# Two-layer cross-attention on one core: inputs laid out by the host, new unit tables, and a split that VectorE does two units after its piece

## The chip, the cores and the metric

The kernel runs on one core of a Trainium2 chip. The metric is device time in microseconds (us) of one execution, the median over several runs.

## The reference, cut to what matters

`x` is (8, 256, 256), `ctx_2048` is (8, 1601, 256), all float32; 16 heads of 16 features. The second layer repeats the attention over the same, un-normed context with its own weights and biases, and adds an MLP of width 1024.

```python
# layer 0
a = layer_norm(ctx, ln_gamma, ln_beta)
Q = heads(x @ Wq.T); K = heads(a @ Wk.T); V = heads(a @ Wv.T)
attn = softmax(where(mask, Q @ K.T * 0.25, -inf))
x = x + tanh(gate) * (merge(attn @ V) @ Wo.T)
# layer 1
h = layer_norm(x, ln1_w, ln1_b)
q = heads(h @ q_w + q_b); k = heads(ctx @ k_w + k_b); v = heads(ctx @ v_w + v_b)
h2 = merge(softmax(masked(q @ k.T * 0.25)) @ v) @ cproj_w + cproj_b + x
y = gelu(layer_norm(h2, ln2_w, ln2_b) @ fc_w + fc_b) @ proj_w + proj_b
out = h2 + y
```

## The kernel before, in words

The program is written out in full, engine by engine, with semaphores. The eight batches of two layers make sixteen attentions, one after the other. The code calls them blocks and numbers them 0, 1, then six times 2 and 3, then 14 and 15; before them stands a start (block -1), after them an end (block 16). `ORDER` says what each block does beside its own attention. `prep` 0 makes the keys, queries and values with which the next block does layer 0 (blocks -1, 0, 2); `prep` 1 makes those of layer 1 (blocks 1, 3, 14). `post` 0 ends layer 0 of the attention before it, `post` 1 ends layer 1 with its MLP (blocks 3, 15, 16).

A block is 52 units: 4 groups of 4 heads by 13 tiles of 128 context rows. In a unit TensorE does the transposed scores of 4 heads (`scores`, into `p_sc`, two halves), one or two chunks of the scores once more in plain orientation for the row maxima of a later group (`chunk`, into `p_mx`, two buffers), a step of one piece of other work (`do_piece`, into the one bank `p_misc`), and the weighing of the unit before (`weigh`, into `p_acc`). ScalarE takes the exponentials (`exps`). VectorE reduces each chunk to maxima (`reduce_chunk`). `DOUBLES` names the units with two chunks; the 16 chunks of a group end some units before the group's first score.

The maximum of a row goes into the matmul itself. The keys and queries are cut into three bf16 parts (`kst`, `qst`), and three more rows of `qst` hold minus the maximum in three bf16 parts. So a group's first `scores` waits on `max_in`: VectorE cuts the maxima (`split_maxima`), the piece `MX` turns them on TensorE (L1493), VectorE copies them out of `p_misc` (L1159), and `maxima_move` on SyncE's queue (SP) writes them to DRAM (L589), waits for that write, and reads them back into `qst` (L592).

The piece tables in `AT` say at which unit a piece ends: `T` (turning 2 context tiles by TensorE transposes, evicted by ScalarE into `ctxt`), `K` (512 keys of 128 features), `Q`, `V`, `XT` and `HT` (turning x and the normed hidden state), `C` (taking the column means out of layer 0's weights), `WO` (output projection), `FC` and `PJ` (the MLP). Those of `STEPS` take 2 or 3 units, one step each. A piece waits until the one before it has left `p_misc` (`misc_saved`).

A `K` or `Q` piece of unit u is then split. ScalarE saves it to `rest` (L905, L909), GpSimd casts the high part (L754), VectorE subtracts and casts the middle part in the visit of unit u + 1 (L1171, L1173; `split = blk.at.get(u - 1)`), GpSimd makes the low part (L756), and SP stores all three parts (`split_out`, L565, L556). `rest` and `parts` have two buffers each, so GpSimd's cast waits until the store of the piece before last has landed. SP does everything in the order of the code: at `FETCH_AT` (units 24, 37, 41) it fetches 4 heads' keys and queries for the next block (`fetch_keys`, `fetch_queries`, 13 DMAs), the fourth lot at the start of the block.

In blocks 0 and 2 the context that they prepare is in `ctxn`. The 7 `T` pieces at units 0 to 8 turn it into `ctxt`, SP stores that to DRAM (`store_turned`), and GpSimd multiplies it by 1/std, spread over all partitions, back into `ctxn` (`scale_turned`, L810); layer 0 takes its keys and values from there, and layer 1, one block later, from `ctxt` loaded again (`load_turned`). Block 1 turns batch 0's context once more. In blocks 1 and 3 SP loads a new context (`ctx_load`, from unit 15), VectorE takes its statistics (units 31 to 44), GpSimd the inverse root, SP stores it as a column of 4-byte words (`store_rstd`, unit 47, L615 and L617) and reads it back for all partitions (`spread_rstd`, unit 51, 800 KB). The last block 3 has no next context and does none of this.

The start loads the raw weights, turns them on TensorE, folds scale, gamma and beta in, norms and turns batch 0's context, makes keys, queries and values, and reduces the first 22 chunks. `pair_output_rows` moves rows of the output weights within SBUF in block 0 (L541, 8 DMAs at unit 20 on SP).

Of the kernel before, what the change touches and what calls it, by code (L numbers as in the profile page):

```python
# [22 lines left out]
F32 = mybir.dt.float32  # L23
# [12 lines left out]
HG = 4  # L36
# [18 lines left out]
DOUBLES = ({1, 3, 11, 15, 19, 23, 26, 31, 36, 41, 44, 50},  # L55
           {1, 3, 10, 12, 19, 23, 25, 27, 35, 41, 43, 50})
# [7 lines left out]
MAXIMA_AT = {9: ("MX", 1), 22: ("MX", 2), 35: ("MX", 3), 48: ("MX", 4)}  # L64
STEPS = {"K": 2, "V": 2, "Q": 2, "FC": 2, "PJ": 3}
SHORT = (("K", 0, 3), ("K", 1, 3), ("V", 6))

# [5 lines left out]
def tiles_at(kind, *units):  # L73
# [17 lines left out]
    15: {5: ("WO", 0), 6: ("WO", 1), 10: ("HT",), **tiles_at("FC", 12, 19, 26, 33), **tiles_at("PJ", 42, 45)},
# [25 lines left out]
class Block:  # L117
# [1449 lines left out]
```

## Time and profile before

| | |
|---|---|
| median of 3 runs | 1896.81 us (1894.07 to 1901.24) |
| the profiled execution's own time | 1885.57 us |
| its span | 1883.8 us |
| start, to the first score of block 0 | 93.2 us |
| the 16 blocks, 93.2 to 1848.7 us | 1755.5 us |
| end, after the last block | 35 us |
| busy: TensorE, VectorE, ScalarE, GpSimd | 92%, 70%, 65%, 26% of the span |

The profiled execution took some 11 us less than the median of the runs. Block boundaries are the first score matmul of a block's unit 0: 93.2, 203.1, 320.1, ... 768.0 (third block 2), 869.4 (third block 3), 989.3, ... 1542.1 (last block 3), 1657.0 (block 14), 1761.3 (block 15). In the timeline a row is one instruction or some equal ones in a run; the brackets at its end give the engine's idle time before it and what ended it. SPq is SP's queue of DMA issues. "remote" and "issue" are waits that the profile ties to no instruction of this kernel.

### The profile page before, as it was taken

How to read it: one execution, taken by the hardware profiler on the slowest of the kernel's cores; microseconds unless marked ns; L12 is line 12 of the kernel's file. 1: busy time of each engine (PE TensorE's matmuls, PEld its weight loads, DVE VectorE, ACT ScalarE, POOL GpSimd, SP SyncE). 2: the span in 40 equal slices, each digit the busy share in tenths (PEclk: the TensorE clock that was granted, in tenths of full speed). 3: DMA queues.
4: the chain of work that ended last, by engine and by line, in shares of the span. 5: the costliest groups of instructions: out<-in, count | busy, mean ns of one | idle time of the engine just before them, and what ended most of it. 6: DMA issues, size and time to landing. Idle time of an engine off the chain costs nothing.

```text
span 1883.8 us, 81832 instructions
## 1 busy us (share of the span) xinstructions
PE 1740.3 (92%) x36614; PEld 1141.9 (61%) x36614; DVE 1327.5 (70%) x2252; ACT 1228.7 (65%) x2238; POOL 495.3 (26%) x609
## 2 busy tenths in 40 slices
PE   6599998999999999999999999999999999998996
PEld 4256655676665756566565665657666575665653
DVE  5576776777768777677667777677776777686752
ACT  3066765776766766677756777567666676676773
POOL 3231021313423042321423124230332304211130
PEclk8799998999999999999999999999999999999998
DMA  8654344252433524343333523425344351433200
GB/s 205 97 144 110 94 129 112 86 148 77 115 95 119 149 80 106 106 134 100 102 81 116 150 75 103 118 87 149 84 109 116 95 149 46 110 91 100 68 4 13
DMA packets 169234, 196.45 MB, mean 104 GB/s; under 512 B 51194, under 2 KB 128731, under 8 KB 168883
## 3 DMA queue, kind: packets, MB, share of 16 engines
q1 hardware_dynamic: 166387, 188.12, 37.6%
q8 instruction: 287, 4.70, 1.1%
q10 hardware_dynamic: 2144, 2.90, 0.7%
q14 instruction: 64, 0.52, 0.1%
q0 software_dynamic: 352, 0.20, 0.1%
HBM read 131.20 MB, written 59.68 MB: 101 GB/s over the span
## 4 chain that ended last, share of the span: by engine, by line
PE 66%; DVE 10%; DMA 10%; issue 5%; POOL 4%; ACT 3%; SPq 2%; POOLq 0%; ACTq 0%
PE p_misc L1352 21%; PE p_sc L1352 15%; PE p_acc L1405 14%; PE p_mx L1352 14%; DMA scr_max<-max_rows 6%; DVE maxes L1081 5%; DMA qst<-scr_max 2%; PE p_misc L1429 2%; DVE rest L1171 1%; POOL parts L756 1%; DMA scr_k<-parts 1%; PE p_misc L1462 1%; POOL parts L754 1%; ACT prob L986 1%; SPq L599 1%
## 5 line engine op out<-in xcount | busy, mean ns | idle before, releaser
L1081 DVE TENSOR_REDUCE maxes<-p_mx 128x1 f32<-128x802 f32 x1024 | 989.6, 986 | 383.4 <-PE p_mx L1352 364.1
L986 ACT ACTIVATE prob<-p_sc 128x512 f32<-128x512 f32 (+1 forms) x1664 | 959.5, 598 | 430.9 <-PE p_sc L1352 384.1
L1352 PE MATMUL p_sc<-qst,kst 100*32 100x256 bf16 x13056 | 715.6, 274 | 48.6 <-DMA qst<-scr_max 43.3
L1352 PE MATMUL p_mx<-kst,qst 97*32 97x401 bf16 x8192 | 583.7, 339 | 29.3 <-DVE maxes L1081 13.3
L1352 PEld LDWEIGHTS p_sc<-qst,kst 100*32 100x32 bf16 x13056 | 417.7, 98 | 303.1 <-issue 56.7
L1405 PE MATMUL p_acc<-prob,vals 128*17 128x256 f32 x6656 | 550.3, 382 | 0.3 <-ACT prob L986 0.3
L1405 PEld LDWEIGHTS p_acc<-prob,vals 128*17 128x17 f32 x6656 | 211.4, 97 | 180.1 <-issue 78.0
L1352 PEld LDWEIGHTS p_mx<-kst,qst 97*32 97x32 bf16 x8192 | 256.7, 97 | 59.7 <-DVE maxes L1081 33.9
L756 POOL TENSOR_TENSOR parts<-rest,parts 128x512 bf16<-128x512 f32 (+1 forms) x139 | 136.1, 979 | 221.0 <-DVE parts L1173 209.4
L789 POOL TENSOR_TENSOR o_pair<-o_tr,o_rec 128x128 f32<-128x128 f32 x64 | 25.7, 402 | 506.3 <-DVE o_rec L1110 506.3
L1352 PE MATMUL p_misc<-wv,ctxt 128*32 128x256 f32 (+1 forms) x1632 | 117.5, 385 | 7.4 <-DVE max_rows L1159 6.2
L1352 PE MATMUL p_misc<-ctxt,wk 128*32 128x512 f32 (+1 forms) x1056 | 114.5, 502 | 0.6
L754 POOL CAST parts<-rest 128x512 bf16<-128x512 f32 (+1 forms) x135 | 71.2, 528 | 156.4 <-ACT rest L905 128.9
L1352 PE MATMUL p_misc<-ctxn,wk 128*32 128x512 f32 (+1 forms) x896 | 98.0, 513 | 4.9 <-DVE max_rows L1159 3.4
L810 POOL TENSOR_TENSOR ctxn<-ctxt,g_t 128x512 f32<-128x512 f32 (+1 forms) x49 | 56.8, 1164 | 165.7 <-ACT ctxt L893 79.4
L1352 PE MATMUL p_misc<-wv,ctxn 128*32 128x256 f32 (+1 forms) x1428 | 97.0, 378 | 0.0
L1171 DVE TENSOR_TENSOR rest<-rest,parts 128x512 f32<-128x512 f32 (+1 forms) x135 | 77.4, 573 | 24.5 <-POOL parts L754 24.5
L905 ACT ACTIVATE rest<-p_misc,cols 128x512 f32<-128x512 f32 x120 | 71.1, 593 | 31.9 <-PE p_misc L1352 31.9
L938 ACT ACTIVATE vals<-p_misc 128x512 f32<-128x512 f32 (+1 forms) x105 | 59.6, 567 | 27.3 <-PE p_misc L1352 27.3
L1352 PEld LDWEIGHTS p_misc<-wv,ctxt 128*32 128x32 f32 (+1 forms) x1632 | 54.7, 109 | 33.2 <-DVE max_rows L1159 10.9
L1107 DVE STREAM_TRANSPOSE o_tr<-o_raw 128x256 f32<-128x256 f32 x64 | 28.5, 445 | 60.1 <-ACT o_raw L994 59.7
L1352 PE MATMUL p_misc<-x_t,wfc 128*32 128x256 f32 x960 | 68.3, 385 | 1.1 <-ACT x_t L951 1.1
(166 smaller groups left out, 1185.6 us busy)
## 6 DMA issues: line engine op xcount, KB each, us to landing
kst<-scr_k SPq DMA_DIRECT2D x384, 200.1 KB
scr_k<-parts SPq DMA_DIRECT2D x94, 384.0 KB, 3.2
ctxn<-in_ctx_dram SPq DMA_DIRECT2D x36, 384.0 KB
qst<-scr_q SPq DMA_DIRECT2D x378, 32.0 KB, 2.9
scr_ctxt<-ctxt SPq DMA_DIRECT2D x28, 384.0 KB, 4.2
ctxt<-scr_ctxt SPq DMA_DIRECT2D x28, 384.0 KB, 5.1
scr_q<-parts SPq DMA_DIRECT2D x15, 384.0 KB, 2.7
g_t<-scr_rstd SPq DMA_DIRECT2D x7, 800.5 KB, 4.7
```

The source lines that it names most:

```text
L754: pool.tensor_copy(ps[:, 0, 0:w], left[:, 0:w]).then_inc(high_ready, 1)
L756: pool.tensor_tensor(ps[:, 2, 0:w], left[:, 0:w], ps[:, 1, 0:w], ALU.subtract).then_inc(low_ready, 1)
L810: pool.tensor_tensor(ctxs[:, js, :, 0:w], ctxt[:, js, :, 0:w], rstd_bc[:, P * js.start:P * js.start + w * nj].rearrange("p (j s) -> p j s" ...
L905: ins = act.activation(left[:, 0:w], res[:, 0:w], ACT.Identity, bias=kbias[blk.prep][:, piece[1]:piece[1] + 1])
L938: act.activation(dst[0:rows, js, :, 0:DH], res[0:rows, 0:D * nj].rearrange("p (j h d) -> p j h d", j=nj, h=H), ACT.Copy).then_inc(misc_sav ...
L986: act.activation(prob[0:rows, u % 2, 2 * half:2 * half + 2, :].rearrange("p h t -> p (h t)"), p_sc[0:rows, half, :], ACT.Exp).then_inc(exp ...
L1081: dve.tensor_reduce(maxes[:, c:c + 1], p_mx[:, c % 2, :, 0:CW], AX.XY, ALU.max).then_inc(chunk_done, 1)
L1107: dve.transpose(o_tr[:, :], o_raw[:, :]).then_inc(den_step, 1)
L1171: dve.tensor_tensor(left[:, 0:w], left[:, 0:w], ps[:, 0, 0:w], ALU.subtract).then_inc(rest_ready, 1)
L1352: ins = mm(into[r0:r1, :], weights[:, r0:r1], moving, start=start, stop=stop)
L1405: ins = mm(p_acc[32 * q:32 * q + VW, 0:T], vals[par][0:rows, j, h, :], prob[0:rows, u % 2, q, :], start=(j == 0), stop=(j == NT - 1))
L1429: ins = nc.tensor.transpose(res[:, o:o + r], ctxn[0:r, j, P * c:P * c + P], ident[0:r, 0:r])
```

## The change

The host hands over some inputs with their axes laid out anew: the context also turned (`ctx_turned`, feature by row), x also turned (`x_turned`), the weights transposed and split as TensorE needs them, the output weights with heads in pairs, all feature vectors as one array of columns, and the value weights in an order that `value_slot` undoes. No arithmetic moves to the host. With that:

- All `T` pieces go, the `XT` pieces of layer 0, and their evictions; the `C` piece moves into the start. `store_turned` and its DRAM copy go. `load_turned` reads the turned input, also in block 0 for block 1. A new `load_scaled` (blocks 1 and 3, units 39 to 47, 5 DMAs of in all 1.7 MB) puts the next context turned into `ctxn` once its statistics are done; `scale_turned` works there in place, in units 0 to 6. `load_x_turned` loads `y` at unit 3 of blocks 0 and 2.
- Start: the turning and saving of weights, the padded rows, the moved value bias and `pair_output_rows` go. `Q` stands first and `C` second; batch 0's context comes turned and is scaled in place by rows of 1/std that a product of `mean_mat` with diagonal tiles spreads into `p_mx`. ScalarE issues its nine loads at once, SP the context plain and then turned.
- Tables: `MX` one unit earlier (8, 21, 34, 47), new `DOUBLES` and `AT`, context loads from unit 5, statistics from unit 18, `store_rstd` at unit 40, `spread_rstd` at 47. `V` 0 of block 3 is done whole in unit 7.
- VectorE splits a `K` or `Q` piece in the visit of unit u + 2.

```diff
-DOUBLES = ({1, 3, 11, 15, 19, 23, 26, 31, 36, 41, 44, 50},
-           {1, 3, 10, 12, 19, 23, 25, 27, 35, 41, 43, 50})
+DOUBLES = ({1, 3, 11, 14, 18, 24, 27, 31, 37, 40, 43, 51},
+           {1, 3, 8, 13, 16, 21, 27, 30, 34, 37, 40, 49})
-MAXIMA_AT = {9: ("MX", 1), 22: ("MX", 2), 35: ("MX", 3), 48: ("MX", 4)}
+MAXIMA_AT = {8: ("MX", 1), 21: ("MX", 2), 34: ("MX", 3), 47: ("MX", 4)}
-    2: {5: ("WO", 0), 7: ("WO", 1), 16: ("XT",), 19: ("Q",),
-        **tiles_at("T", 0, 1, 2, 3, 4, 6, 8), **k_at(11, 13, 15, 17, 21, 24, 27, 29),
-        **tiles_at("V", 31, 34, 37, 40, 43, 46, 47)},
-    3: {4: ("XT",), 5: ("WO", 0), 6: ("WO", 1), 10: ("HT",), 15: ("Q",), **k_at(1, 3, 8, 13, 17, 21, 28, 29),
-        **tiles_at("FC", 12, 19, 26, 33), **tiles_at("V", 24, 31, 37, 39, 47, 50, 34), **tiles_at("PJ", 42, 45)},
+    1: {5: ("WO", 0), 7: ("WO", 1), 16: ("XT",), 20: ("Q",), **k_at(2, 4, 10, 11, 23, 26, 29, 30),
+        **tiles_at("V", 33, 36, 39, 42, 45, 49, 50)},
+    2: {5: ("WO", 0), 7: ("WO", 1), 20: ("Q",), **k_at(10, 13, 16, 17, 23, 26, 29, 30),
+        **tiles_at("V", 33, 36, 39, 42, 45, 49, 50)},
+    3: {4: ("XT",), 5: ("WO", 0), 6: ("WO", 1), 11: ("HT",), 16: ("Q",), **k_at(1, 3, 10, 14, 18, 23, 25, 28),
+        **tiles_at("FC", 13, 20, 27, 33), **tiles_at("V", 7, 30, 36, 38, 49, 51, 31), **tiles_at("PJ", 42, 45)},
-STATS_AT = {31: 0, 32: 1, 34: 2, 36: 3, 38: 4, 40: 5, 44: 6}
+STATS_AT = {18: 0, 20: 1, 22: 2, 25: 3, 28: 4, 32: 5, 36: 6}
+SCALE_AT = {k: k for k in range(7)}
-CTX_LOAD_AT = 15
+CTX_LOAD_AT = 5
 TURNED_LOAD_AT = 26
+SCALED_LOAD_AT = 39
+RSTD_OUT_AT = 40
+RSTD_IN_AT = 47
-FIRST = ([("XT",)] + [("T", k) for k in range(7)] + [("K", 0, c) for c in range(4)]
-         + [("Q",), ("K", 1, 0), ("K", 1, 1), ("K", 1, 2), ("S",), ("K", 1, 3), ("MX", NG)])
+FIRST = ([("Q",), ("C",)] + [("K", 0, c) for c in range(4)]
+         + [("K", 1, 0), ("K", 1, 1), ("K", 1, 2), ("S",), ("K", 1, 3), ("MX", NG)])
...
+            def load_scaled(b, k):
+                if k == 0:
+                    hold(sp, ctx_stats, b + 1)
+                js = turned_part(k)
+                sp.dma_start(ctxs[:, js, :, :], ctx_turned[b, :, js, :, :]).then_inc(scaled_in, 16)
...
-                pool.wait_ge(misc_saved, blk.misc(("T", k)) + 1)
+                    pool.wait_ge(scaled_in, 16 * (CTX_PARTS + 1) * blk.prep_b)
-                pool.tensor_tensor(ctxs[:, js, :, 0:w], ctxt[:, js, :, 0:w],
+                pool.tensor_tensor(ctxs[:, js, :, 0:w], ctxs[:, js, :, 0:w],
...
-                    split = blk.at.get(u - 1) if blk.attends else piece
+                    split = blk.at.get(u - 2) if blk.attends else piece
...
-                    if blk.n0 == 0 and u == 20:
-                        pair_output_rows()
...
+            act.dma_start(wq[0], wq0).then_inc(wq_in, 16)
+            act.dma_start(cols[:, 0:26], vectors).then_inc(vectors_in, 16)
+            act.dma_start(wk[0], wk0).then_inc(wkv_in, 16)
+            act.dma_start(wv[0], wv0).then_inc(wkv_in, 16)
             act.dma_start(mask_u, mask).then_inc(mask_in, 16)
...
+            act.dma_start(wo[:, :, :, :], w_out).then_inc(loaded, 16)
+            act.dma_start(w1[:, :, :, :], wqkv1).then_inc(loaded, 16)
+            act.dma_start(wfc[:, :, :], w_fc).then_inc(loaded, 16)
+            act.dma_start(wpj[:, :, :], w_pj).then_inc(loaded, 16)
...
+            def spread_first_rstd():
+                dve.wait_ge(const_made, 3)
+                dve.wait_ge(ctx_rstd, 1)
+                for j in range(NT):
+                    dve.tensor_scalar(diag[:, P * j:P * j + P], ident[:, :], rstd[:, j:j + 1], float(D),
+                                      ALU.mult, ALU.mult).then_inc(diag_made, 1)
+            def scale_first(k):
+                ...
+                dve.tensor_tensor(ctxt[:, js[0]:js[-1] + 1, :, :], ctxt[:, js[0]:js[-1] + 1, :, :],
+                                  p_mx[:, a // 2, a % 2, o:o + P * nj].rearrange("p (j s) -> p j s", j=nj
+                                                                                 ).unsqueeze(2).broadcast_to([P, nj, CH, P]),
+                                  ALU.mult).then_inc(first_scaled, 1)
```

## Rows read from the trace of the kernel before

**Rows 1.** The page's parts 1 and 4: busy time by engine, and the chain by engine.

```profile
PE 1740.3 (92%) x36614; PEld 1141.9 (61%) x36614; DVE 1327.5 (70%) x2252; ACT 1228.7 (65%) x2238; POOL 495.3 (26%) x609
PE 66%; DVE 10%; DMA 10%; issue 5%; POOL 4%; ACT 3%; SPq 2%; POOLq 0%; ACTq 0%
```

**Rows 2.** Stretch, us, busy by engine (a block 2, block 3, last block 3), clock, DMA, GB/s.

```profile
768.00:869.40 101.40, 99.46 (x2178) 67.26 (x2179) 78.05 (x125) 74.14 (x134) 25.09 (x32) 1.00 0.45 131
869.40:989.30 119.90, 112.24 (x2419) 73.63 (x2416) 86.25 (x153) 78.50 (x146) 39.27 (x44) 1.00 0.36 92
1542.10:1657.00 114.90, 110.10 (x2416) 73.77 (x2412) 80.95 (x127) 78.42 (x146) 36.60 (x42) 1.00 0.31 81
```

**Rows 3.** The same, units 0 to 9 of a block 2 and of block 14.

```profile
768.00:787.60 19.60, 19.40 (x401) 12.73 (x402) 14.40 (x23) 15.43 (x29) 8.43 (x8) 1.00 0.44 126
1657.00:1672.70 15.70, 15.16 (x376) 11.11 (x373) 13.78 (x23) 11.79 (x22) 0.40 (x1) 1.00 0.68 194
```

**Rows 4.** Groups by line: context transposes of the blocks.

```profile
L1429 PE MATMUL p_misc<-ident,ctxn 128*128 128x128 f32 (+1 forms) x216 | 38.0, 299 | 3.7 <-issue 2.1 <-DVE x L1203 1.2 <-DVE wv L1164 0.3
```

**Rows 5.** Timeline of the first block 1: a turning piece that waits.

```profile
216.66 0.97 PE L1429 MATMUL p_misc<-ident,ctxn 128*128 128x128 f32 x4 [2.08 <-issue]
```

**Rows 6.** Waits of TensorE in the blocks: total us, times, longest.

```profile
PE p_sc L1352 <- DMA qst<-scr_max: 43.3, 29, 6.6
PE p_misc L1352 <- DVE max_rows L1159: 10.2, 23, 0.8
PE p_misc L1462 <- DVE max_rows L1159: 8.8, 7, 1.3
```

**Rows 7.** Waits of the whole run: VectorE's split behind GpSimd.

```profile
DVE rest L1171 <- POOL parts L754: 24.5, 22, 6.3
```

**Rows 8.** Timeline, units 9 to 13 of a block 3: the maxima's way.

```profile
892.40 0.20 DVE L1159 COPY max_rows<-p_misc 24x128 bf16<-24x128 bf16 x1
894.20 0.41 SPq L589 DMA_DIRECT2D scr_max<-max_rows  x1
898.53 0.25 SPq L592 DMA_DIRECT2D qst<-scr_max  x1
900.07 0.40 PE L1352 MATMUL p_sc<-qst,kst 100*32 100x256 bf16 x8 [1.69 <-DMA qst<-scr_max]
```

**Rows 9.** Timeline, units 22 to 26 of a block 2: the same way.

```profile
816.25 0.20 DVE L1159 COPY max_rows<-p_misc 24x128 bf16<-24x128 bf16 x1
818.05 1.06 SPq L589 DMA_DIRECT2D scr_max<-max_rows  x1
822.27 0.40 PE L1352 MATMUL p_sc<-qst,kst 100*32 100x256 bf16 x8 [0.98 <-DMA qst<-scr_max]
```

**Rows 10.** Timeline, end of a block 3: the store of 1/std.

```profile
756.07 0.39 SPq L615 DMA_DIRECT2D scr_rstd<-rstd  x1
765.96 3.84 DVE L1081 TENSOR_REDUCE maxes<-p_mx 128x1 f32<-128x802 f32 x4 [5.65 <-remote]
```

**Rows 11.** Timeline of block 0, units 21 to 26.

```profile
142.86 5.51 SPq L541 DMA_DIRECT2D wo<-wo  x8
153.29 0.62 PE L1352 MATMUL p_sc<-qst,kst 100*32 100x256 bf16 x8 [4.01 <-DMA qst<-scr_max]
```

**Rows 12.** Timeline of block 14, units 31 to 33.

```profile
1723.46 0.23 DVE L1171 TENSOR_TENSOR rest<-rest,parts 128x65 f32<-128x65 f32 x1 [6.31 <-POOL parts L754]
1724.88 0.87 PE L1352 MATMUL p_mx<-kst,qst 97*32 97x401 bf16 x8 [4.56 <-DVE maxes L1081]
```

**Rows 13.** The chain of the start: start us, us, what.

```profile
22.33 0.95 DVE ctxn L1231 x2
29.63 1.92 PE p_sc L1352 x16
42.44 6.60 DMA scr_q<-o_t
52.35 5.29 DMA kst<-scr_mask
```

More of the change, by code:

```diff
@@ L482, in fetch_queries @@
             hs = slice(HG * k, HG * k + HG)
-            for buf in range(2):
-                hold(engine, parts_out[buf], 16 * blk.uses_through(4 if k < 2 else 8, buf))
+            if blk.n0 < 0 and k == 0:
+                hold(engine, parts_out[0], 16)
+            else:
+                for buf in range(2):
+                    hold(engine, parts_out[buf], 16 * blk.uses_through(4 if k < 2 else 8, buf))
             m = k // 2
@@ L504, in _ @@
                 ctx_load(sp, 0, k)
-            with nc.allow_non_contiguous_dma(reason="feature vectors as columns, once"):
-                for dst, src in ((c_g0, gamma0), (c_b0, beta0)):
-                    sp.dma_start(dst, src.rearrange("(c p) -> p c", p=P)).then_inc(raw_loaded, 16)
+            for k in range(CTX_PARTS + 1):
+                js = turned_part(k)
+                sp.dma_start(ctxt[:, js, :, :], ctx_turned[0, :, js, :, :]).then_inc(turned_in, 16)
+            with nc.allow_non_contiguous_dma(reason="rows of ones, once"):
                 sp.dma_start(xin[0][:, :, :], x[0].rearrange("(p t) d -> p t d", t=TT)).then_inc(x_in, 16)
@@ L647, in visit @@
                         split_out(blk, piece)
-                    if blk.n0 in (0, 2) and piece == ("T", NT // 2):
-                        for k in range(CTX_PARTS + 1):
-                            store_turned(blk, k)
+                    if blk.n0 in (0, 2) and u == 3:
+                        load_x_turned(blk)
                     if piece == ("WO", 1) and blk.post == 0 and blk.prep == 0:
@@ L791, in output @@
                                    ).then_inc(o_scaled, 1)
-            def move_value_bias():
-                pool.wait_ge(bias_saved, 3)
-                with nc.allow_non_contiguous_dma(reason="a vector from columns, a bias spread over rows, once"):
-                    pool.dma_start(scr_vb.rearrange("(c p) -> p c", p=P), cols[:, 39:41]).then_inc(vb_moved, 16)
-                    pool.wait_ge(vb_moved, 16)
-                    for q in range(HG):
-                        pool.dma_start(vb_pad[0][32 * q:32 * q + DH, :],
-                                       scr_vb.rearrange("(g q d) -> q d g", q=HG, d=DH)[q]).then_inc(vb_moved, 16)
             def scale_turned(blk, k):
@@ L1224, in visit @@
             def visit(blk):
-                if not blk.attends and blk.prep == 0:
+                if blk.n0 < 0:
+                    fold_queries()
                     ctx_stat_tiles(blk, range(NT))
@@ L1271, in visit @@
                         do_piece(blk, piece)
-                    if blk.n0 < 0 and piece == ("Q",):
+                    if blk.n0 < 0 and piece == ("C",):
+                        spread_first_rstd()
+                        for k in range(NT // 2 + 1):
+                            scale_first(k)
+                    if blk.n0 < 0 and piece == ("K", 0, 3):
                         ctx_stat_tiles(make_block(0, 0), range(NT))
```

429 lines of the change are left out of this document (193 added, 236 removed).

## The prediction

> **What bounds the kernel now.** I read the page first: TensorE is busy for 92% of the span and carries 66% of the chain that ends last; VectorE and ScalarE stand at 70% and 65% [rows 1]. Then the stretches, one block each: in a block 2 TensorE is busy for 99.5 of 101.4 us, in a block 3 for 112.2 of 119.9 [rows 2]. So inside the blocks the time is TensorE's work, in order, plus some holes. A piece of work taken off TensorE shortens its unit at once, as long as VectorE (78 of those 101.4 us) keeps up. Third, the waits of TensorE, for the holes: the largest is a group's first score behind the maxima's way through DRAM, 43.3 us in 29 waits; two more, 10.2 and 8.8 us, are pieces that wait until VectorE has copied the maxima out of the bank [rows 6]. The timeline then shows the holes that come once or once a loop [rows 5, 8 to 12]. Outside the blocks lie the start (93.2 us) and the end (35 us); the end is not touched.
>
> **The change, part by part.** All terms are against the profiled execution's own 1885.57 us (1883.8 us of span and 1.8 around it). The median of the runs is 11.2 us more, and I carry that over.
>
> *Turning work.* The 216 transposes of context tiles in the blocks take 38.0 us [rows 4], 0.176 each. They stand on the path: units 0 to 9 take 19.60 us in a block 2, and 15.70 us in block 14, which has the same doubles, the same two output pieces and no turning [rows 3]. The difference, 3.9 us, is less than a set's 26 x 0.176 = 4.6 because VectorE then limits (13.78 of 15.70 us). I take 3.9 for block 0 and the six blocks 2, and 4.6 for block 1, whose turning lay beside other pieces: 27.3 + 4.6 = 31.9. Seven turnings of x (blocks 0 and 2) go at 4 x 0.176 = 0.7 each: 4.9. Together **36.8 us**; the ends are 31 (the blocks at VectorE's limit throughout) and 43 (all 38.0 and 4.9). The piece C leaves block 0 for the start; I count it nowhere. The evictions on ScalarE and the stores of the turned context go too, off the path. In their place SP issues as many loads: 5 from the turned context in blocks 1 and 3, none of which TensorE waits for before unit 9 of the next block.
>
> The Trainium skill (TensorE: Matmul & The Clock Gate, Part 4: PE-mode transpose) gives about 275 ns for a 128x128 transpose inside a kernel. By that the 216 and the 28 would be worth 67 us. The row decides: four in a run overlap, and cost 0.176 each.
>
> *Holes that come once.* In block 0 eight DMA issues of output rows, 5.51 us, stand on SP before the maxima, and the score waits 4.01 us [rows 11]; the clock then falls to its lower level for some us: **6** (4 to 7). In block 1 a turning piece waits 2.08 us for the last one's eviction, which waits for the stores [rows 5]: **3** with the unit after it (2 to 4).
>
> *Maxima one unit earlier.* Of the 43.3 us, 4.0 are block 0's and 6.6 the longest, which is the stop of the next paragraph; 32.7 are left. In a block 3 the copy ends at 892.6, SP issues at 894.2, the read-back at 898.5, and the score waits 1.69 us [rows 8]: a unit of 1.2 to 2.1 us covers that. In blocks of `prep` 0 and in 14 the second maxima don't gain. There SP stands in the store of the queries: the copy is done at 816.45, the issue comes at 818.05, and the score waits 0.98 [rows 9]. Q ends a unit later now (20) and its split two visits later, so SP frees at about the same unit, 24. Block 1 has Q at 20 as well. Nine such blocks keep 9 us; 24 can go, I take **20** (10 to 30).
>
> *The copy.* Of the 19.0 us behind the copy [rows 6] I take 12 back: in the visit of units 8, 21 and 34 no split stands before the copy any more, and HT ends 3 units after the maxima instead of one. Against it, TensorE now turns the maxima in the unit after the last chunk. Where that unit holds no piece (46, before the turning in 47), a reduction and five small steps of VectorE last longer than the unit, by some 0.6 us; 15 such blocks are 9 us. Net **3** (-9 to 12).
>
> *Split two visits later.* VectorE stood 24.5 us behind GpSimd's cast [rows 7]. TensorE felt it where both chunk buffers were full: in block 14 VectorE stood 6.31 us and TensorE 4.56 [rows 12]. I take **6**, that hole and what the clock lost on it. What is queued behind the wait: the store on SP comes a unit later, and `fetch_keys` of unit 24 now goes ahead of the store of the sixth key piece (unit 26) and fills SP until about unit 31; GpSimd's cast of the eighth (unit 30) waits for that store. It is a short one (65 columns), so I let it cost nothing; the lower end is a hole of 4.56 us in every block with that table (rival 4).
>
> *Store of 1/std.* After it every engine stands: VectorE 5.65 us, `remote` [rows 10]. The last block 3, without it, takes 114.9 instead of 119.9 [rows 2]. The store moves from unit 47 to 40, where nothing covers it better: **0** (-18 to 10).
>
> *Start.* Gone from the chain: the 6.60 us of the query store, and SP's six query issues no longer stand before the keys [rows 13]. New before the first keys: 13 diagonal tiles and scaling in place. The trace shows neither; by VectorE's 0.475 for a 128x256 step [rows 13] a diagonal is between half and all of that, 3.1 to 6.2 us, and the two scalings before the first key piece are 1 to 2 us. They replace 7.3 us from norming to the first key matmul (22.33 to 29.63) [rows 13]. The folds and the mask now stand beside GpSimd's root. I take **5** (-10 to 12).
>
> Sum: 36.8 + 6 + 3 + 20 + 3 + 6 + 0 + 5 = 79.8. The profiled execution comes to 1806 us, the median to 1896.8 - 79.8 = **1817 us**.
>
> **The rivals.**
> 1. *VectorE becomes the bound.* It needs 78 us of work in a block 2 [rows 2], and that block is to shrink to some 95. If the light units (0 to 8, 46 to 51) run at VectorE's pace and the waits behind it grow by as much as the transposes save in half of them, 18 us of the 36.8 and the 3 of the copy go: 1838. For it: 13.78 busy of 15.70 us [rows 3]. Against it: the new doubles leave most light units single.
> 2. *The loads at the start collide.* ScalarE issues 3.1 MB of later weights at once, beside SP's two contexts of 1.7 MB. At the 194 GB/s of [rows 3] that is 16 us; if it goes ahead of the contexts, the start loses 10 us instead of gaining 5: 1832. The Trainium skill (DMA: Bandwidth & Descriptors, Issuing engines are not separate DMA queues) says that all issuers' transfers share the same 16 engines and interleave, which speaks for it; no run here shows these loads side by side.
> 3. *The waits go altogether.* The nine blocks' maxima, the 9 us at unit 46 and the 4 that I held back, and 5 more of the waits behind the splits: 27 us, 1790.
> 4. *Slower: SP comes too late.* The later split holds SP in `split_out`, the cast waits for a store, VectorE for the cast, TensorE for VectorE, at 4.56 us each time [rows 12]. Once in each of the 14 blocks that split, it costs 64 us: 1881. It needs 18 such holes to eat the 80 us; twice in each block it is 1945. Against it: with the old tables that happened once in 14 blocks, and the cast now has a unit more.
> 5. *The stop after the store grows* because the scaled loads and a fetch now lie beside it: 8 us instead of 5 in six blocks, 1835.
>
> **How the numbers follow.** Forecast 0.50; VectorE 0.16; start 0.12; waits gone 0.14; SP too late 0.05, of which 0.03 end slower and 0.02 level; the stop 0.03. The range 1775 to 1860 takes in the first three rivals and the ends of the unknown costs; most of what it leaves out is the slow side of rival 4. About 0.5% (9.5 us) is what a measurement of this kernel can tell from no change. Faster 0.95, same 0.02, slower 0.03.
>
> **What would show it.** Right: units 0 to 9 of a block 2 near 15.7 us, a block 2 near 95 and a block 3 near 113; no score that waits for `qst<-scr_max` into units 13, 39 and 52, still about 1 us into unit 26 in blocks 2; a stop of 4 to 5 us near unit 43 of blocks 1 and 3; the first score near 88 us. Wrong: VectorE's idle time in a block 2 near nothing, a start above 93 us, or rows of L1171 behind L754 in most blocks.

## The result and the profile after

The change makes the kernel slower: 1921.98 us median (1918.88 to 1932.71, 4 runs) against 1898.98 us (1894.07 to 1901.24, 4 runs), a ratio of 1.0113 with a 95% interval of 1.0084 to 1.0141. The forecast was 1817 us (1775 to 1860), so 105 us are missing. The profiled execution took 1919.66 us (span 1917.9).

The page of the kernel after, parts 1 and 4, answers to [rows 1]:

```profile
PE 1729.4 (90%) x36352; PEld 1100.4 (57%) x36352; DVE 1311.9 (68%) x2256; ACT 1182.7 (62%) x2162; POOL 488.0 (25%) x599
PE 57%; DVE 13%; issue 10%; POOL 7%; SPq 5%; DMA 5%; ACT 4%; POOLq 0%; ACTq 0%
```

Less of the chain is TensorE's (57% after 66%), more is VectorE's, GpSimd's and "issue". The work went, and waits came. The same in stretches, a block 2, a block 3, the last block 3 and units 0 to 9 of a block 2, against [rows 2, 3] (columns as there):

```profile
784.40:887.10 102.70, 97.13 (x2149) 62.92 (x2145) 76.17 (x123) 70.41 (x126) 25.04 (x32) 0.98 0.42 109
887.10:1014.90 127.80, 115.43 (x2415) 75.05 (x2411) 85.55 (x154) 77.10 (x146) 40.35 (x45) 0.97 0.46 105
1580.40:1696.30 115.90, 111.08 (x2419) 75.45 (x2412) 80.45 (x128) 77.13 (x146) 36.46 (x42) 1.00 0.31 80
784.40:799.00 14.60, 14.27 (x352) 10.03 (x348) 12.58 (x21) 11.21 (x20) 8.36 (x8) 1.00 0.48 119
```

Units 0 to 9 of a block 2 fell from 19.60 to 14.60 us, further than the 15.70 forecast; yet the whole block is 102.7 us and not 95, and a block 3 is 127.8 and not 113. TensorE's waits in the blocks, against [rows 6]:

```profile
PE p_misc L1447 <- DVE max_parts L1069: 39.1, 33, 3.7
PE p_sc L1318 <- DMA qst<-scr_max: 24.8, 11, 12.5
PE p_mx L1318 <- DVE maxes L1053: 11.8, 11, 1.7
PE p_misc L1318 <- POOL g_t L759: 9.1, 5, 1.8
PE p_misc L1318 <- DVE max_rows L1131: 6.3, 23, 0.3
```

The score's wait for the maxima's way fell from 43.3 to 24.8 us, as meant. Of these, 3.4 and 12.5 us are block 0's first score, which ends the start; inside the blocks the wait fell from 40 to 12.3 us. In its place stands a wait that was small in the kernel before: the turning of the maxima (L1447, L1493 before) behind VectorE's last step on them, 39.1 us in 33 waits. The same wait before:

```profile
PE p_misc L1493 <- DVE max_parts L1097: 3.3, 2, 2.2
```

By unit, the 39.1 us are 10.0 at unit 47 (14 waits), 18.0 at unit 34 (10 waits), 9.3 at unit 21 of blocks 0 and 2 (7 waits) and 1.9 at unit 8.

Two places show where blocks grew; blocks 3 also got new holes of about 2 us each at units 22, 32 and 40, which e6 and e10 take up again. First unit 43 of a block 3, timeline of the kernel after, against [rows 10]; and the stretch after it:

```profile
980.88 0.43 SPq L601 DMA_DIRECT2D scr_rstd<-rstd  x1
981.35 0.68 SPq L603 DMA_DIRECT2D scr_rstd<-rstd  x1
982.53 6.00 SPq L559 DMA_DIRECT2D kst<-scr_k  x6
993.51 0.42 DVE L1193 SCALAR_TENSOR_TENSOR y<-p_misc,hid 128x256 f32<-128x256 f32 x1 [6.75 <-remote]
993.70 1.27 ACT L936 ACTIVATE prob<-p_sc 128x512 f32<-128x512 f32 x2 [6.84 <-remote]
```

```profile
984.00:994.00 10.00, 5.29 (x105) 3.51 (x96) 1.73 (x4) 1.57 (x4) 0.00 (x0) 0.92 0.75 32
```

Behind the store of 1/std the DMA engines are 75% busy and move 32 GB/s, and ScalarE and VectorE stand almost 7 us, released by nothing of their own ("remote"). In the kernel before it was 5.65 us for VectorE [rows 10].

Second, units 24 to 35 of a block 2, timeline of the kernel after, against [rows 12]:

```profile
834.85 0.38 SPq L546 DMA_DIRECT2D scr_k<-parts  x1
835.34 3.86 SPq L559 DMA_DIRECT2D kst<-scr_k  x6
839.98 4.84 SPq L489 DMA_DIRECT2D qst<-scr_q  x6
844.93 0.53 SPq L546 DMA_DIRECT2D scr_k<-parts  x1
849.42 0.24 POOL L733 CAST parts<-rest 128x65 bf16<-128x65 f32 x1 [1.55 <-DMA scr_k<-parts]
849.70 0.23 DVE L1143 TENSOR_TENSOR rest<-rest,parts 128x65 f32<-128x65 f32 x1 [2.17 <-POOL parts L733]
852.22 0.22 PE L1447 MATMUL p_misc<-ident_h,max_parts 128*24 128x128 bf16 x1 [2.59 <-DVE max_parts L1069]
```

This is the chain that rival 4 described: the sixth piece's store (844.93) stands behind the fetch, the eighth's cast waits for it, VectorE for the cast and TensorE for VectorE, 2.59 us.

### The profile page after: what moved, and what is told of

It reads as the page before. It is cut to its first block, busy times and chain, and to the rows that moved or that the text cites. A ratio compares the mean times of both kernels' runs of the same rounds, so it can differ in the third digit from the quotient of the medians.

```text
span 1917.9 us, 81213 instructions
## 1 busy us (share of the span) xinstructions
PE 1729.4 (90%) x36352; PEld 1100.4 (57%) x36352; DVE 1311.9 (68%) x2256; ACT 1182.7 (62%) x2162; POOL 488.0 (25%) x599
## 4 chain that ended last, share of the span: by engine, by line
PE 57%; DVE 13%; issue 10%; POOL 7%; SPq 5%; DMA 5%; ACT 4%; POOLq 0%; ACTq 0%
PE p_misc L1318 20%; PE p_acc L1371 12%; PE p_sc L1318 12%; PE p_mx L1318 12%; DVE maxes L1053 7%; SPq L559 2%; POOL parts L735 2%; SPq L489 2%; DMA scr_k<-parts 2%; ACT prob L936 1%; DMA scr_max<-max_rows 1%; ACT rest L859 1%; POOL parts L733 1%; DMA scr_ones<-max_parts 1%; DVE rest L1143 1%
## 5 line engine op out<-in xcount | busy, mean ns | idle before, releaser
L1318 PE MATMUL p_sc<-qst,kst 100*32 100x256 bf16 x13056 | 724.2, 275 | 36.3 <-DMA qst<-scr_max 24.8
L1371 PE MATMUL p_acc<-prob,vals 128*17 128x256 f32 x6656 | 559.7, 384 | 4.7 <-issue 4.4
L1318 PEld LDWEIGHTS p_mx<-kst,qst 97*32 97x32 bf16 x8192 | 247.6, 97 | 76.8 <-DVE maxes L1053 49.2
L1318 PE MATMUL p_misc<-ctxt,w 128*32 128x512 f32 (+1 forms) x1056 | 114.5, 512 | 9.7 <-ACT z L911 5.3
L1318 PE MATMUL p_misc<-w,ctxt 128*32 128x256 f32 (+1 forms) x1632 | 113.7, 380 | 2.7 <-DVE max_rows L1131 2.2
L779 POOL TENSOR_TENSOR ctxn<-ctxn,g_t 128x512 f32<-128x512 f32 (+1 forms) x49 | 55.7, 1167 | 226.4 <-DMA g_t<-scr_rstd 226.4
L1318 PE MATMUL p_misc<-w,ctxn 128*32 128x256 f32 (+1 forms) x1428 | 101.1, 389 | 0.0
L1318 PE MATMUL p_misc<-ctxn,w 128*32 128x512 f32 (+1 forms) x896 | 99.8, 512 | 0.0
L1318 PE MATMUL p_misc<-wpj,g_t 128*32 128x256 f32 x896 | 68.3, 407 | 17.0 <-POOL g_t L759 9.1
L892 ACT ACTIVATE vals<-p_misc 128x512 f32<-128x512 f32 (+1 forms) x105 | 59.5, 566 | 35.9 <-PE p_misc L1318 35.6
L1318 PEld LDWEIGHTS p_misc<-w,ctxt 128*32 128x32 f32 (+1 forms) x1632 | 54.6, 108 | 27.4 <-DVE max_rows L1131 4.4
```

The costliest lines, as they stand in the source:

```text
L779: pool.tensor_tensor(ctxs[:, js, :, 0:w], ctxs[:, js, :, 0:w], rstd_bc[:, P * js.start:P * js.start + w * nj].rearrange("p (j s) -> p j s" ...
L892: act.activation(dst[0:rows, js, :, 0:DH], res[0:rows, 0:D * nj].rearrange("p (j h d) -> p j h d", j=nj, h=H), ACT.Copy).then_inc(misc_sav ...
L1318: ins = mm(into[r0:r1, :], weights[:, r0:r1], moving, start=start, stop=stop)
L1371: ins = mm(p_acc[32 * q:32 * q + VW, 0:T], vals[par][0:rows, j, value_slot(h), :], prob[0:rows, u % 2, q, :], start=(j == 0), stop=(j == N ...
```

## The experiments

All ratios are against the kernel before, measured beside each version on the same chip; 0.01 is about 19 us, and the brackets are 95% intervals. A **hole** below is a unit's length, first score to first score, less 0.87 us for scores and weighing, 0.345 for each chunk and its piece's matmuls, as units without a wait have them. By that estimate the kernel before has some 1597 us of work in its blocks and 158 of holes, the one after some 1551 and 232.

**e1 to e3: the store of 1/std.** e1 puts this into the kernel after, e2 into the one before (and reads it back through a view); e3 moves the store of single numbers back.

```
-    sp.dma_start(scr_rstd[0:FULL].rearrange("(j p) -> p j", p=P), rstd[:, 0:NT - 1])
-    sp.dma_start(scr_rstd[FULL:S].unsqueeze(1), rstd[0:LAST, NT - 1:NT])
+    sp.dma_start(scr_rstd.rearrange("(p j) -> p j", j=NT), rstd[:, :])
...
e3:  RSTD_OUT_AT = 40 -> 47,  RSTD_IN_AT = 47 -> 51
```

> The kernel after, with 1/std of the context rows stored as 128 rows of 13 numbers in a row (52 bytes) instead of 1601 single numbers, and read back through a view; units, order and amounts as they were. Theory 1: the single-number store is the stop of units 40 to 47 of five blocks of kind 3 (some 10 us each) and of 8 us in block 1, so about 55 us go: 1922 - 55 = 1867 us (1855 to 1880), blocks of kind 3 near 117 us. Rival: the stop comes of what is issued there as well, the load of the context and the key and query fetch of unit 41, and any store has to wait behind them: less than 10 us go, 1912 us or more, blocks of kind 3 stay near 127 us.

> The kernel before, with the same edit of the store alone. Theory 1: the store stopped the engines there too, for 4 to 5 us in five blocks and in block 1: 1899 - 24 = 1875 us (1865 to 1885). Rival (the stop is a half-clock stretch after a hole that something else opens): 1899 +- 5 us.

> The kernel after, with the store of single numbers put back from unit 40 to 47 and its reading back from 47 to 51, the load of the context still at 39 to 47. Theory 1a: the store costs more in the new place because the context load and the fetch of unit 41 are on the rings with it: the stop falls from 10 to 5 us, 1922 - 28 = 1894 us (1885 to 1903). Theory 1b: the stop is the store's own and has the same size anywhere: 1922 +- 6 us.

e1: 1863.81 us, 0.9821 [0.9797, 0.9845]. e2: 1852.53 us, 0.9763 [0.9729, 0.9797]. e3: 1916.28 us, 1.0092 [1.0077, 1.0107]. Seven such stores cost 55 us in the kernel after (1.0113 to 0.9821) and 45 in the one before, double what I expected of e2. The 10 us between them are hardly more than the intervals leave open. The same block 3 in e1, and the page's packets of after and of e1:

```profile
850.70:971.90 121.20, 113.62 (x2419) 73.91 (x2412) 85.58 (x154) 77.12 (x146) 40.46 (x45) 0.99 0.41 111
```

```profile
DMA packets 162913, 200.91 MB, mean 105 GB/s; under 512 B 44045, under 2 KB 120237, under 8 KB 162309
```

```profile
DMA packets 152512, 201.14 MB, mean 108 GB/s; under 512 B 33644, under 2 KB 109836, under 8 KB 151908
```

10,401 packets are gone, all of them under 512 B, and no "remote" wait is left on any engine, in e1 or in e2. That is close to 7 x (1601 - 128) = 10,311. The Trainium skill (DMA: Bandwidth & Descriptors, Rules for kernel authors) says that a last dimension with a stride becomes one descriptor per element; the trace agrees with that count. In e3 blocks 3 fall from 126.4 to 119.7 us on average and blocks 2 grow from 102.9 to 110.4: the stop moves with the store and keeps its size (theory 1b). With the store out of both kernels the one after is still slower (0.9821 against 0.9763, some 11 us, where 80 us less were forecast), so it isn't the main cause.

**e4: the maxima back one unit later**, with the pieces on those units one later too.

```
-MAXIMA_AT = {8: ("MX", 1), 21: ("MX", 2), 34: ("MX", 3), 47: ("MX", 4)}
+MAXIMA_AT = {9: ("MX", 1), 22: ("MX", 2), 35: ("MX", 3), 48: ("MX", 4)}
```

> The kernel after, with the maxima piece back one unit later (9, 22, 35, 48) and the pieces that then stood on these units one unit later too. Theory 3: in the earlier place TensorE waits 39.1 us in all for VectorE's maxima of the last chunks (3.3 us in the kernel before); that goes to under 10 us, the waits of the scores for the maxima's way through DRAM grow from 24.8 to about 40 us, and 10 to 20 us are left: 1902 to 1912 us. Rival (the prediction's step): the earlier place is worth its 20 us and the waits on VectorE come from the later splits: 1935 to 1945 us.

1942.61 us, 1.0222 [1.0198, 1.0246]. My theory fell: the earlier place, with the pieces around it, is worth 21 us in these tables, as the prediction had it, in spite of TensorE's new wait. In blocks 3 units 12 and 13 get 4 us of holes back. The 21 us are those of a whole table: the score's waits alone grew from 24.8 to 30.4 us, and new waits behind VectorE came with them.

**e5, e11, e12: the inputs alone.** e5 is the kernel after with the tables, the lag of the split and the store's place of before, and the row store; e11 moves its statistics, scaled load and store early, as in after; e12 is e5 with the split two behind.

```
e5:  AT, DOUBLES, MAXIMA_AT, STATS_AT of before without ("T", k), and XT only in 1, 3, 14
e12: -split = blk.at.get(u - 1)    +split = blk.at.get(u - 2)
```

> The kernel after with the tables of the kernel before: its inputs stay handed over with axes laid out (no turning piece, no store of turned tiles, no turning of x in the blocks that make layer 0), but pieces, double chunks, maxima pieces (9, 22, 35, 48), statistics (31 to 44), the store of 1/std (47, read back at 51) and the split one unit behind stand as before; the store is the one in rows of e1 and e2. To be set beside e2 (1852.5 us: before with that store). Theory A: the planned work that the layout takes from TensorE, 46 us by unit counts, comes out as time, and the new tables and lag give it back: 1800 to 1815 us. Rival B: with the turning pieces gone the first units of a block run into the wait for the maxima that they covered, wherever the tables stand: 1840 to 1860 us.

> The kernel of e5 (1841.4 us, 0.9715 of before: inputs laid out, tables of before, row store) with the statistics at 18 to 36, the context load at 5, the scaled load at 39 and the store of 1/std at 40 and its reading back at 47, as in the kernel after. Theory: with the turning pieces gone GpSimd stands 13.7 us in the wait for 1/std at the start of each block of kind 2 and its output step behind it keeps unit 5 waiting (+4 us); the earlier store removes that: 15 to 25 us less, 0.958 to 0.964 of before. Rival: unit 9 or 12 takes the hole over (the wait for the maxima of group 1): less than 6 us, 0.968 or more.

> The kernel of e5 with the one edit that VectorE splits a piece in the second unit that follows it. Theory A: the later split is a loss in any table, as in e1 against e6 (0.982 to 0.972): 10 to 25 us slower than e5, 0.977 to 0.985 of before. Theory B: it was a loss only with the new tables, whose key pieces stand close together at 26, 29, 30: within 6 us of e5, 0.968 to 0.975.

e5: 1841.41 us, 0.9715 [0.9682, 0.9748], 9 us below e2 by ratio, with intervals that overlap a little. Of 46 us of planned work about 9 came out, which is rival B. (The two profiled executions are 29 us apart, but e2's was its slowest and e5's its fastest.) In these two traces most units that held a turning piece are 0.6 to 0.8 us shorter in blocks 2, as forecast, and other units grow: 5, 9 and 10 of blocks 2 by 3.6 us together, and unit 10 of blocks 3, which held no turning, by some 2 us. One reason is that GpSimd stands in the wait for 1/std, now that the units it lay beside are short. Timeline of e5, unit 5 of a block 2:

```profile
300.20 1.52 POOL L776 TENSOR_TENSOR ctxn<-ctxn,g_t 128x512 f32<-128x512 f32 x1 [13.66 <-DMA g_t<-scr_rstd]
301.67 0.40 POOL L765 TENSOR_TENSOR o_pair<-o_tr,o_rec 128x128 f32<-128x128 f32 x1
302.11 0.45 DVE L1082 STREAM_TRANSPOSE o_t<-o_pair 128x256 f32<-128x256 f32 x1 [3.32 <-POOL o_pair L765]
302.21 0.40 PE L1314 MATMUL p_sc<-qst,kst 100*32 100x256 bf16 x2 [2.28 <-issue]
```

GpSimd's output step comes behind the scaling, and the output projection behind that. e11: 1830.56 us, 0.9675 [0.9641, 0.9709], 8 us less by ratio (the intervals overlap a little), between the two expectations. The holes of units 5, 9 and 10 are gone (blocks 2 take 98.3 us for 100.9), while block 1 grew by 5.7 us and each block 3 by 1.4. e12: 1902.61 us, 1.0054 [1.0035, 1.0072]: the later split by itself costs 64 us there, more than theory A had.

**e6 to e8: three single edits on e1.**

```
e6: split = blk.at.get(u - 2) -> blk.at.get(u - 1)
e7: FETCH_AT = (24, 37, 41) -> (22, 37, 41)
e8: STATS_AT = {18: 0, 20: 1, 22: 2, 25: 3, ...} -> {24: 0, 26: 1, 28: 2, 30: 3, ...}
```

> The kernel of e1 (1863.8 us) with VectorE's split one unit behind its piece again instead of two. Theory A: the later split is what fills units 34 (third key piece of a half waits for buffers), 25 and 47 in blocks of kind 2 and 32 and 40 in kind 3: 20 to 30 us go, 1835 to 1845 us. Rival B (the prediction's: the later split keeps VectorE from waiting for ScalarE's and GpSimd's steps): it gets 6 us or more slower, 1870 us and above. In between: the lag is worth nothing by itself.

> The kernel of e1 with the first fetch of the next block's keys and queries on SyncE's queue at unit 22 instead of 24, so ahead of the stores of key pieces 5 and 6 and not between them. Theory (rival 4 of the prediction): the sixth piece's store stuck behind that fetch is the hole of unit 34 and 36 (1.2 to 3.1 us in blocks 0, 1, kind 2 and 14), about 20 us in all: 1843 us (1838 to 1852). Rival: the hole moves to the fifth piece or to unit 25, less than 5 us go: 1859 us or more.

> The kernel of e1 with the statistics of the next context batch at units 24 to 36 instead of 18 to 36. Theory: the pair of statistics tiles at unit 20 and 22 stands ahead of the last maxima of group 2 on VectorE and makes the hole of unit 22 in blocks of kind 3 and 16 to 22 in block 1 (2.3 to 3.6 us each): 13 to 20 us go, 1844 to 1851 us. Rival: the hole is the split that stands there, or comes back at a later unit with more statistics per unit: less than 5 us go, 1859 us or more.

e6: 1841.03 us, 0.9719 [0.969, 0.9748]: the later split costs 19 us in these tables too, in blocks 3 (120.2 us in e1, 116.2 in e6). It does spare VectorE what the prediction said it would, the wait behind GpSimd's cast, in e1 and in e6:

```profile
DVE rest L1139 <- POOL parts L730: 24.1, 23, 2.7
```

```profile
DVE rest L1139 <- POOL parts L730: 44.3, 25, 4.6
```

Yet e6, with the longer wait, is the faster one. e7: 1860.38 us, 0.9827 [0.9795, 0.9858], and e8: 1861.42 us, 0.9825 [0.9787, 0.9863]: nothing, both theories fell. In e7 unit 34 of blocks 2 keeps its hole (1.2 to 3.5 us) though the sixth store no longer stands behind the fetch: what the trace of after names as the releaser wasn't the only one that was late. Unit 34 keeps its hole in e6 as well, so the lag isn't its only cause either.

**e9 and e10: chunks further ahead, then earlier pieces**, each on top of the one before, from e6.

```
e9:  EARLY = 6 -> 7
e10: 0, 1, 2: Q at 18; the fifth to eighth K at 20, 24, 27, 29; V at 31, 33, 37, 40, 43, 46, 48;
        other pieces moved by a unit left out
     3: V 3 at 39, PJ at 43 and 46
```

> The kernel of e6 (1841.0 us, 0.972 of before: row store, split one unit behind) with the score chunks whose maxima are taken seven chunks ahead of their group's use at a block's start instead of six, so that the last chunk of a group lies two units before the maxima piece and not one. Theory: the maxima piece in its earlier unit makes TensorE wait for VectorE's last maxima (1.3 us waits at units 21, 34, 47 with a drop to half clock behind some), and this takes that away: 15 to 25 us less, 0.958 to 0.964 of before (1815 to 1826 us). Rival: TensorE then waits for VectorE at another piece of the same unit (VectorE is late there, not the piece early): less than 5 us, 0.969 or more.

> e9 with other tables: key and query pieces of blocks 0, 1 and kind 2 so that the sixth key piece (24) is stored before the fetch of unit 24 is issued and the last two (27, 29) after it, and the second projection of kind 3 one unit later (43, 46). Theory: the sixth piece's store behind the fetch holds a buffer and makes the hole of unit 34 and 35 (some 5 us a block of kind 2 in e6), and the gelu of the fourth tile comes 1.8 us too late for unit 40 (2.1 us a block of kind 3): 20 to 40 us less than e9, about 0.945 of before (1780 to 1805 us). Rival: the holes of units 34 and 35 are VectorE's own lateness, not the store's: less than 12 us.

e9: 1819.55 us, 0.9614 [0.958, 0.9648], 20 us less. TensorE's wait for the last maxima in e1, e6 and e9:

```profile
PE p_misc L1443 <- DVE max_parts L1065: 42.1, 34, 3.1
```

```profile
PE p_misc L1443 <- DVE max_parts L1065: 27.9, 33, 1.5
```

```profile
PE p_misc L1443 <- DVE max_parts L1065: 3.4, 8, 0.9
```

The lag of the split and the one chunk of lead make up this wait between them. e10: 1782.49 us, 0.9421 [0.9391, 0.9452], 36 us less: by block lengths some 28 in blocks 0, 1 and 2 and 8 in blocks 3, where the gelu no longer comes 1.8 us late for unit 40. e10 moved both the sixth store ahead of the fetch and the last two key splits away from unit 34; after e7 I can't put its 28 us on one of them.

**e13 and e14: SyncE's order.** The store of a piece waits for its split. It is issued in the unit of the split, behind the maxima's write of the unit between; the split stays two behind.

```
-    if kind in ("K", "Q"):
-        split_out(blk, piece)
+    stored = blk.at.get(u - (0 if blk.n0 == 1 else 2)) if blk.attends else piece
+    if stored and stored[0] in ("K", "Q"):
+        split_out(blk, stored)
e14: the same on e1, for Q of blocks 0, 1, 2 and 14 alone
```

> The kernel of e12 (1902.6 us, 1.005 of before) in which SyncE issues the store of a key or query piece in the unit of its split, so behind the maxima's write of the unit between, in all blocks but 1; the split stays two units behind. Theory Q: that queue is what the late split cost, the wait of unit 25 (4.3 + 2.3 us in blocks of kinds 2 and 3) goes: 50 to 65 us less, 0.970 to 0.980 of before. Rival E: the engines are late by themselves: less than 15 us, 0.997 or more.

> The kernel of e1 (0.982 of before, split two behind, new tables) in which only the store of the query piece of blocks 0, 1, kind 2 and 14 is issued at unit 22, behind the maxima's write of unit 21. Theory Q: in the new tables this one store stands before the maxima's write, and unit 25 costs 0.9 to 2.3 us (and 1.6 at 26) a block of kind 2: 8 to 18 us less, 0.973 to 0.978. Rival E: 3 us or less, and the lag's 19 us lie in kind 3 alone (units 6, 18, 19, 22, 32, where no store stands before a write).

e13: 1784.33 us, 0.9422 [0.938, 0.9463]: 120 us less than e12, twice what theory Q had, by the order of the same transfers on one queue. The timeline of e12 around unit 25 of a block 2, SyncE and the score that waits:

```profile
576.83 0.36 SPq L537 DMA_DIRECT2D scr_q<-parts  x1
580.89 0.36 SPq L546 DMA_DIRECT2D scr_k<-parts  x1
581.35 0.42 SPq L570 DMA_DIRECT2D scr_max<-max_rows  x1
584.22 0.25 SPq L573 DMA_DIRECT2D qst<-scr_max  x1
585.80 0.62 PE L1314 MATMUL p_sc<-qst,kst 100*32 100x256 bf16 x8 [4.04 <-DMA qst<-scr_max]
```

and of e13, the same block:

```profile
557.24 0.36 SPq L537 DMA_DIRECT2D scr_q<-parts  x1
557.69 0.48 SPq L570 DMA_DIRECT2D scr_max<-max_rows  x1
560.55 0.25 SPq L573 DMA_DIRECT2D qst<-scr_max  x1
561.29 0.38 SPq L546 DMA_DIRECT2D scr_k<-parts  x1
```

In e12 SyncE stands in the key store until VectorE's split and GpSimd's last step are done, and the maxima's write stands behind it; in e13 the write goes 3.6 us ahead of that store. TensorE's wait for the maxima's way, whole run, e12 and e13:

```profile
PE p_sc L1314 <- DMA qst<-scr_max: 80.9, 26, 4.3
```

```profile
PE p_sc L1315 <- DMA qst<-scr_max: 10.3, 8, 3.0
```

e14: 1863.67 us, 0.9839 [0.9795, 0.9884], no gain: in the new tables only Q stands so, and there the split's price is not the queue (rival E). By the trace of e1 it probably is where the split lands in blocks 3: at unit 22 TensorE waits 1.7 us behind VectorE's maxima, at 32 it waits 1.3 us behind ScalarE, which waits for GpSimd; in e6 the first is 0.6 us and the second is gone. No run moves that alone.

**e15 to e18: the fastest version, and the split once more.** e15 is e10 with the stores one unit later on SyncE, the first fetch at 25, output projections at 5 and 6, block 14 with nearly the table of blocks 2 and layer 1's weights folded at unit 3 of block 0. e16 changes the start in four places. e17 gives blocks 3 the table and maxima of before with split and store two behind; it also folds the weights at unit 40 and moves one fetch of the start. e18 differs from e17 in the lag alone.

```
e16: sp.dma_start(scr_ones, ...) ahead of the context's loads
     act.wait_ge(turned_in, 80) ahead of w_out, wqkv1, w_fc, w_pj
     the wait for the stored mask moved to the first fetch of keys
     the first store of 1/std and scaled load moved behind the first maxima's write
e18: lag of split and store in blocks 3: 2 -> 1
```

> e10 (0.942 of before) with the stores one unit later on SyncE's queue, behind the maxima's write, the first fetch at 25, the output projection at 5 and 6, block 14 with the tables of kind 2, and VectorE's folding of layer 1's weights at unit 3 of block 0. Theory Q: units 25 (0.8 to 2.4 us), 8 (1.5 us) and block 14's 34 and 35 go: 12 to 25 us less, 0.929 to 0.936. Rival: the maxima come no earlier, since VectorE is the later one there: less than 6 us, 0.939 or more.

> e15 with another start: the rows of ones stored ahead of the context's loads, SyncE's wait for the stored mask moved to the first fetch of keys, ScalarE's four later weights issued once the first context has landed, and the first store of 1/std and scaled load behind the first maxima's write. Theory: the chain of the start goes through the store of the ones (17 us), the mask's (7 us) and five issues before the maxima (4 us); 5 to 15 us less than e15, first score at 75 to 84 us instead of 89. Rival: another wait takes its place (the context's landing and VectorE's statistics): less than 3 us.

> e16 (0.935 of before) with blocks of kind 3 as in e13: table, double chunks and maxima (9, 22, 35, 48) of before, split and store two units behind the piece; folding of layer 1's weights at unit 40 of block 0, and in the start the third fetch ahead of the scaled load. Kind 3 took 111.7 us in e13 and 113.4 in e16, and unit 7 of block 0 waits 5.6 us for that fetch in e16: 10 + 6 us less than e16, 0.924 to 0.929 of before (1748 to 1758 us if before is 1892). Rival: kind 3 was quiet in e13 only because its neighbours were slow: 0.932 or more.

> e17 with split and store one unit behind the piece in kind 3 too, still behind the maxima's write where both fall into one unit. Theory Q (the queue made the price of the later split): with the store out of the way one and two units are alike within 6 us. Theory P (the forecast's: VectorE waits less for ScalarE and GpSimd when it splits later): e18 is 8 to 20 us slower than e17, by the holes of units 10, 12 and 23 in kind 3 (1.4, 1.8 and 1.2 us in the kernel before). Rival E (a late split is bad in itself): e18 is 8 us or more faster.

e15: 1777.14 us, 0.9391 [0.9348, 0.9434], not told apart from e10; blocks 2 kept 97.1 us (97.5 in e10), but folding layer 1's weights at unit 3 of block 0 made TensorE wait 5.3 us there. e16: 1769.51 us, 0.9349 [0.9305, 0.9393], first score at 84.9 us instead of 89.8: 8 us by ratio, as the theory has it, though the intervals overlap and less of it lies in the start than it named. e17: **1759.72 us, 0.933** [0.9314, 0.9345], the lowest of all, not told apart from e16 by the intervals, and it misses the 0.924 to 0.929 expected: blocks 3 fell to 111.9 us, but block 0 got a hole of 5.9 us at unit 10 for the one of unit 7. e18: 1798.54 us, 0.9532 [0.9518, 0.9546], 38 us slower than e17: theory P, far beyond its price. Stretches of e17, a block 2 and a block 3:

```profile
709.40:804.90 95.50, 94.16 (x2152) 69.98 (x2149) 78.72 (x124) 70.31 (x126) 25.10 (x31) 1.00 0.45 117
804.90:916.80 111.90, 110.05 (x2413) 72.84 (x2405) 85.18 (x154) 77.45 (x146) 40.47 (x45) 1.00 0.45 120
```

These are the 95 and 113 us that the prediction named. In e18 unit 10 of a block 3, timeline:

```profile
625.11 0.69 DVE L1141 TENSOR_TENSOR rest<-rest,parts 128x512 f32<-128x512 f32 x1 [1.93 <-POOL parts L731]
626.18 0.20 DVE L1129 COPY max_rows<-p_misc 24x128 bf16<-24x128 bf16 x1
626.44 1.11 PE L1411 MATMUL p_misc<-ident,normed 128*128 128x128 f32 x4 [3.12 <-DVE max_rows L1129]
```

With the split one behind, the maxima's copy stands on VectorE behind a split that waits for GpSimd, and TensorE waits 3.12 us for the bank; two behind, the copy comes first. In the whole run VectorE waits 29.4 us behind GpSimd's cast in e18 and 12.8 in e17, and the scores wait 1.9 us in all for the maxima's way in e17 and 0.5 in e18, so SyncE's queue is not the reason here. So the later split is good where nothing else stands behind its store and its new units are free.

## Why the prediction was wrong, point by point

- **Turning work: right, and larger.** 46 us of work left the blocks (36.8 forecast), and units 0 to 9 are 14.60 us, though the 216 transposes of [rows 4] are 208 in the blocks and 8 in the start. The sum's rule that a piece taken off TensorE "shortens its unit at once" held in most units; what failed is that nothing was priced to come back elsewhere. e5 alone gave 9 of the 46 by ratio, since waits that the turning covered (unit 5, GpSimd behind 1/std) came out.
- **Holes that come once: right.** The score's 4.01 us in block 0 are 0.62, and unit 6 of block 1 went from 4.78 to 1.22 us, part of it the store's (e2).
- **Maxima one unit earlier: right.** Without the start and the two waits that the prediction set aside, the score's waits are 29.4 us before, not 32.7 (3.4 of the 43.3 are the start's), and 12.3 after: 17 us for 20. e4 gives 21 for the whole table. What is left lies at unit 26, as forecast, but for one wait at unit 13 of block 0.
- **The copy: half of it left out.** The 12 us back are right: 19.0 us behind the copy became 6.3. So is "0.6 us; 15 such blocks are 9 us": unit 47 waits 10.0 us. But the same wait at units 21 and 34, 27 us more, was priced at nothing. Unit 21's is gone in blocks 0 and 2 with the split one behind (e6), all of it nearly with a chunk more of lead (e9); these runs took 19 and 20 us out.
- **Split two visits later: the step that failed.** "I take 6" was a loss of 19 us in the tables of the change (e6) and of 64 in the old ones (e12). VectorE's wait behind GpSimd's cast, 24.5 us before [rows 7], hardly fell; more than half of it now lies at unit 34 of blocks 0 and 2:

```profile
DVE rest L1143 <- POOL parts L733: 23.0, 22, 3.4
```

  I asked what is queued behind the wait and named the fetch and the cast, not the maxima's write on SyncE (e12, e13) and not VectorE's own last maxima (e1, e6). The mechanism itself holds in other tables: e17 against e18 shows 38 us for it.
- **"I let it cost nothing":** the late pieces of units 26 to 30. The hole of [rows 12] came in blocks of that table, at 1.2 to 4 us instead of 4.56; e10 gained 36 us by other places for these pieces and for PJ. Rival 4 had named the chain and got 0.05.
- **Store of 1/std: sign and size.** 0 was forecast. By ratio the move lost 10 us, give or take as much, and 45 lay there to be had in the kernel before. [rows 2, 10] showed 5 us a block. The traces of before and e2 place some 30 of the 45: 4 us in each of five blocks 3, 9 in block 1, 1 in the start; where the rest lies they don't show.
- **Start: 99.6 us** instead of 88. Without the single-number store it is 90.9 (e1): 8.7 us of the 11.6 are that store again, and the first score's 12.5 us of waiting are 2.6 there. The rest of the forecast gain was probably eaten by rival 2's collision: VectorE waits 12.3 us in all for the first context (2.4 before), and the rows of ones take 17.34 us to land behind the loads (4.5 before). The start's chain in the kernel after, its longest DMA steps:

```profile
7.32 17.34 DMA scr_ones<-max_parts
27.18 6.71 DMA scr_mask<-g_t
85.97 12.05 DMA scr_max<-max_rows
```

  With the ones and the later weights moved, among other steps (e16), the ones land in 4.0 us, VectorE waits 7.1 and the first score comes 4.9 us earlier; how much of that is the collision alone no run separates.

By runs that take one step after the other back or put it right, 10 + 19 + 20 + 36 = 85 of the 105 us return. That is what the versions gained, the 10 is no surer than its interval, and the 36 may hold gains that the forecast never counted on. Of the rest some 3 are the start's; 17 or so stay open.

## What to carry to other kernels

Before moving a step that makes a queue wait, list every later instruction on that queue and on the engines that it feeds: in e12 and e13 the order of a store and a 24-row write on one issuing queue decided 120 us. When work is taken off the bounding engine, price the waits that it covered before counting it. And look at the element size of small stores first: seven vectors written as single numbers cost 45 to 55 us, while the turning of all contexts kept TensorE busy for 35.9 us in the blocks.

## What the runs showed of the hardware

- Behind a store of 1601 single 4-byte numbers the DMA engines were 75% busy for 10 us and moved 32 GB/s, ScalarE and VectorE stood up to 6.8 us and TensorE 4.55; behind the same store as 128 rows of 52 bytes (e1) no such wait is left. I had expected a stop of 4 to 5 us.
- The same short wait of TensorE had two prices. At unit 22 of blocks 3 in e1 TensorE waits 1.66 us behind VectorE; where the granted clock then stays at 1.00 (2.4 GHz) the hole is 2.3 us, where it falls to 0.50 (1.2 GHz) for some us it is 2.7 to 3.6. The stretch after that wait in two such blocks:

```profile
677.80:681.00 3.20, 3.20 (x32) 0.99 (x36) 2.52 (x5) 0.60 (x1) 2.55 (x3) 0.54 0.38 125
1348.00:1351.20 3.20, 2.93 (x60) 1.53 (x56) 2.60 (x6) 1.15 (x2) 2.42 (x3) 1.00 0.38 125
```

  In the stretches above, a block 2 and a block 3 have a granted clock of 0.98 and 0.97 in the kernel after and of 1.00 in e17.
